# Three scan steps a group instead of four, with the output and state sums of a group inside the next group's second step

## The chip, the cores and the metric

The kernel runs on all 8 NeuronCores of one Trainium2 chip. Each core computes one of the 8 sequences of the batch; the cores share nothing. The metric is the device time of the slowest core in microseconds.

## The reference

Per sequence of 4096 positions and 1024 features, with 16 heads of 64:

```python
xn = layernorm(x)
q, k, v = xn @ W_q, xn @ W_k, xn @ W_v
aK, aC = sigmoid(xn @ Wg_K + bg_K), sigmoid(xn @ Wg_C + bg_C)
# per head, in order of time
C  = aC[:, None] * C
G  = aK[:, None] * G + outer(k, k @ C)
S  = outer(aK, aK) * S + outer(k, k)
C  = C + outer(q, v)
o  = q @ (S @ C - G)
out = x + concat(o) @ W_o + gelu(xn @ tern(W1).T + b1) @ tern(W2).T + b2
# tern(W): clip(round(W / mean|W|), -1, 1), taken at full matrix scale
```

## The kernel before, in words

The kernel has two stages. Stage A (about the first 1164 us) does the layer norm, the projections, the scan and the output projection, chunk by chunk: CH = 32 chunks c of 128 positions. In its shadow the two feed-forward matrices are made ternary in 64 tiles. Stage B does the feed-forward part; the change doesn't touch it.

The recurrence is done in chunked form. A chunk has two groups g of four pairs of heads, numbered n = 2c + g. A group takes four steps on TensorE, each a bundle of small matmuls:
- step a: U = K'Q (into banks pU) and B (banks pB). VectorE masks them into U_sb and B_sb.
- step b: pT = state x Xs + Kt x U_sb. VectorE multiplies it with PR into F_sb.
- step c: M (banks pU) from F_sb, masked by VectorE into M_sb, and W (banks pB), copied by ScalarE into Wn_sb.
- step d: the output in pT from the states, M_sb, V and Wn_sb, copied by ScalarE into attn; then the state sums in pB[0] and pS, which VectorE turns into the new states SCG (five operations).

So a chunk is eight steps s = 0 to 7, and behind each there is a gap that is filled with dense pieces, in an order written out by hand in gap_units: "g" is half of a gate product (index 0 for K, 1 for C), followed on ScalarE by Exp into e_scr and, once both halves are there, by a softplus (Ln) into spK or spC; "cum" is a prefix sum over the chunk as a matmul on spK or spC, followed by two Exps; "q" and "k" are quarters of a projection for two chunks; "v" and "wo" are halves; "col" is one matmul whose result decay (VectorE) turns into SS; "f1" belongs to the feed-forward part and fills the last two chunks. The pieces for chunk c + 1 are made in chunk c. All pieces go by turns into two PSUM banks, pD[0] and pD[1]: a piece waits until the piece two places before it has been emptied by ScalarE (for "col": by decay on VectorE).

Every engine works its own list in order. ScalarE's order in a slot s is: its part of the step, a late softplus, the copies of the gap's pieces, one operation for a weight tile, and rstd for the layer norm in odd chunks at s = 0 and 2:

```python
if late is not None:
    softplus(late)
for u in gaps[s]:
    evict(u)
    if u[0] == "g" and u[3] == 1:
        late = u
if tern_at.get((c, s), 64) < 64:
    sums(tern_at[(c, s)])
elif tern_at.get((c, s), 64) > 64:
    from_int(tern_at[(c, s)] - 65)
```

The slots for weight tiles are in tern_slots: nine in two chunks. In the first half of stage A a slot takes the sum of |W| of a tile (sums, 64 slots), in the second half a tile is scaled and rounded on VectorE (to_int), converted on ScalarE (from_int) and clipped on VectorE. Tiles are loaded by SyncE into two buffers, one slot ahead; SyncE too works in order, so a load stands behind the transpose of xn (turn_xn) in slots 1 and 3 of odd chunks, which waits for norm on VectorE. Kt and Zt are transposes of IAKp and IRZ, made by DMA. The weights come in by GpSimd's queue at the start, in the order of wnames.

## Time and profile before

| | |
|---|---|
| median of 3 runs | 2037.98 us (2034.76 to 2236.71) |
| profiled execution | 2036.05 us |
| its span on the slowest core | 2034.5 us (others from 2017.2) |
| TensorE matmul busy | 1908.0 us, 94% |
| VectorE, ScalarE busy | 810.9 us (40%), 887.2 us (44%) |
| mean granted clock of TensorE | 0.983 of full speed |
| step a of chunk 0; end of the last piece of stage A | 82.2 us; about 1164 us |

The busy share of the matmul engine counts pipelined matmuls with modelled ends, so what it waits for says more than what it is busy with. The profile gives for each idle time of an engine the instruction whose result ended it. The granted clock is the share of 2.4 GHz that TensorE was given.

### The profile page before, as it was taken

To read this page: it belongs to the slowest core of one execution; us is meant where nothing else is said; L and a number is where in the kernel's file an instruction comes from. 1 tells how busy PE (TensorE), PEld (TensorE's weight loads), DVE (VectorE), ACT (ScalarE), POOL (GpSimd) and SP (SyncE) were. 2 spreads that over 40 slices of the span, in tenths; PEclk is the share of its full clock that TensorE was granted. 3 is DMA by queue.
4 is the path that set the end of the run, shared out by engine and by line. 5 is a ranking of instruction groups with operands and counts; after the bars stand their busy time and mean duration, and the time that the engine had idled before them with its cause. 6 is when DMAs were issued, how large, how long until landed. Compare 5 with 4: busy or idle time off the path is not lost.

```text
span 2034.5 us, 45862 instructions; the slowest of 8 cores (2017.2 to 2034.5 us)
## 1 busy us (share of the span) xinstructions
PE 1908.0 (94%) x18096; PEld 1233.7 (61%) x18096; DVE 810.9 (40%) x1435; ACT 887.2 (44%) x1672; POOL 42.8 (2%) x43
## 2 busy tenths in 40 slices
PE   3789999999999999988999999999999999999999
PEld 1456556665666456645665766666666666666664
DVE  1255556565567676766675321111111101111110
ACT  3255666566555656565655332222222222222220
POOL 1000000000000000000000000000000000000000
PEclk8889999999999999999999999999999999999999
DMA  9944455344544665565548961111211121111111
GB/s 166 192 128 137 121 141 138 110 124 136 151 121 136 171 188 146 137 171 147 141 114 143 165 177 54 51 63 63 63 63 63 63 63 37 48 63 53 53 53 42
DMA packets 227847, 223.41 MB, mean 110 GB/s; under 512 B 172564, under 2 KB 172724, under 8 KB 227640
## 3 DMA queue, kind: packets, MB, share of 16 engines
q1 hardware_dynamic: 221256, 207.38, 38.3%
q0 software_dynamic: 6384, 13.11, 4.1%
q8 instruction: 150, 2.46, 0.5%
q14 instruction: 57, 0.47, 0.1%
HBM read 142.33 MB, written 49.28 MB: 94 GB/s over the span
## 4 chain that ended last, share of the span: by engine, by line
PE 77%; ACT 6%; DMA 6%; issue 4%; SPq 3%; DVE 3%; another core or an unknown queue 0%; ACTq 0%; POOL 0%; DVEq 0%; POOLq 0%
PE pD L562 12%; PE pD L758 11%; PE pB L740 10%; PE pU L740 10%; PE pD L543 9%; PE pS L758 5%; PE pT L758 5%; PE pD L593 4%; DMA wstage<-w 2%; DMA wq_sb<-wq 2%; SPq L267 2%; PE pD L558 1%; ACT spC L819 1%; PE pD L571 1%; ACT wstage L832 1%
## 5 line engine op out<-in xcount | busy, mean ns | idle before, releaser
L898 ACT ACTIVATE h_fm<-pU,b_sb 128x256 bf16<-128x256 f32 x240 | 113.7, 474 | 482.2 <-PE pU L740 482.2
L740 PE MATMUL pU<-xn_fm,W1T 128*128 128x256 bf16 x1920 | 229.8, 273 | 3.1 <-ACT h_fm L898 3.1
L740 PE MATMUL pB<-xn_fm,W1T 128*128 128x256 bf16 x1920 | 230.3, 273 | 0.0
L740 PEld LDWEIGHTS pU<-xn_fm,W1T 128*128 128x128 bf16 x1920 | 188.1, 98 | 28.4 <-issue 3.4
L740 PEld LDWEIGHTS pB<-xn_fm,W1T 128*128 128x128 bf16 x1920 | 188.4, 98 | 22.4
L898 ACT ACTIVATE h_fm<-pB,b_sb 128x256 bf16<-128x256 f32 x240 | 113.7, 474 | 96.1 <-PE pB L740 96.1
L800 ACT ACTIVATE e_scr<-pD 128x512 f32<-128x512 f32 x128 | 76.3, 597 | 153.0 <-PE pD L562 151.6
L1113 DVE TENSOR_TENSOR outB_sb<-pT,xB_sb 128x512 f32<-128x512 f32 x16 | 11.1, 691 | 320.9 <-PE pT L758 320.9
L562 PE MATMUL pD<-wv_sb,xn_fm 128*128 128x512 bf16 x512 | 122.5, 383 | 13.5 <-ACT V_tm L794 6.7
L562 PE MATMUL pD<-wgc_sb,xn_fm 128*128 128x512 bf16 x512 | 132.2, 405 | 0.0
L952 DVE TENSOR_TENSOR M_sb<-pU,consts_s 128x512 bf16<-128x512 f32 x128 | 82.4, 685 | 117.1 <-PE pU L651 117.1
L543 PE MATMUL pD<-xn_fm,wq_sb 128*128 128x256 bf16 x1024 | 123.0, 278 | 6.2 <-DMA wq_sb<-wq 3.7
L593 PE MATMUL pD<-wo_sb,attn 128*128 128x512 bf16 x512 | 118.3, 379 | 6.4 <-ACT V_tm L794 5.9
L543 PE MATMUL pD<-xn_fm,wk_sb 128*128 128x256 bf16 x1024 | 119.5, 276 | 4.2 <-DMA wk_sb<-wk 4.2
L562 PE MATMUL pD<-wgk_sb,xn_fm 128*128 128x512 bf16 x512 | 122.2, 382 | 0.0
L758 PE MATMUL pD<-W2Ta,h_fm 128*128 128x512 bf16 x512 | 115.7, 379 | 0.0
L543 PEld LDWEIGHTS pD<-xn_fm,wq_sb 128*128 128x128 bf16 x1024 | 98.6, 99 | 21.4 <-issue 8.4
L543 PEld LDWEIGHTS pD<-xn_fm,wk_sb 128*128 128x128 bf16 x1024 | 98.8, 99 | 19.6 <-issue 4.4
L952 DVE TENSOR_TENSOR U_sb<-pU,consts_s 128x512 bf16<-128x512 f32 x128 | 82.0, 681 | 62.2 <-PE pU L606 61.2
L1113 DVE TENSOR_TENSOR outB_sb<-pD,xB_sb 128x512 f32<-128x512 f32 x32 | 22.1, 692 | 198.9 <-PE pD L758 198.9
L1094 DVE TENSOR_TENSOR xB_sb<-xB_sb,yp_sb 128x1024 f32<-128x1024 f32 x32 | 39.1, 1222 | 130.6 <-DMA yp_sb<-ypart 130.5
L562 PEld LDWEIGHTS pD<-wgc_sb,xn_fm 128*128 128x128 bf16 x512 | 52.5, 103 | 62.4 <-issue 13.2
(137 smaller groups left out, 2943.8 us busy)
## 6 DMA issues: line engine op xcount, KB each, us to landing
wstage<-w SPq DMA_DIRECT2D x128, 512.0 KB, 4.9
x_sb<-x SPq DMA_DIRECT2D x32, 512.0 KB, 4.5
xB_sb<-x SPq DMA_DIRECT2D x32, 512.0 KB, 5.8
y<-outB_sb SPq DMA_DIRECT2D x32, 512.0 KB, 3.0
ypart<-out_sb SPq DMA_DIRECT2D x32, 256.0 KB, 3.9
w1scr<-wout SPq DMA_DIRECT2D x32, 256.0 KB, 5.2
w2scr<-wout SPq DMA_DIRECT2D x32, 256.0 KB, 5.0
yp_sb<-ypart SPq DMA_DIRECT2D x32, 256.0 KB, 5.4
```

The source lines that it names most:

```text
L267: e.dma_start(w2_piece(f, 0, D), dw2s[:, 128 * f:128 * (f + 1)], transpose=True).then_inc(q_w2t, 16)
L543: mm = e.matmul(out[:, 256 * b:256 * (b + 1)], w[:, D * k + 128 * j:D * k + 128 * (j + 1)], xn_fm[cc % 2][:, 256 * k:256 * (k + 1)], start ...
L558: e.matmul(out[:, :], sel[u[2]], bias[:, 512 * h:512 * (h + 1)], start=True, stop=False, skip_group_check=True)
L562: mm = e.matmul(out[:, :], xn_fm[(cc // 2) % 2][:, at:at + 128], W[n][:, D * k + 512 * h:D * k + 512 * (h + 1)], start=(kind == "v" and k ...
L593: mm = e.matmul(out[:, :], attn[cc % 2][:, 128 * k:128 * (k + 1)], W["wo"][:, D * k + 512 * h:D * k + 512 * (h + 1)], start=(k == 0), stop ...
L740: mm = e.matmul(f1_banks[fc % 4][:, 0:256], w1_piece(fc, k), xn_fm[t % 2][:, 256 * k:256 * (k + 1)], start=(k == 0), stop=(k == 7), skip_g ...
L758: mm = e.matmul(f2_banks[r][:, :], h_fm[p % 2][:, at:at + 128], w2_piece(fc, 512 * (r % 2), 512), start=(fc == 0), stop=(fc == 31), skip_g ...
L800: e.activation(e_scr[:, 512 * h:512 * (h + 1)], src[:, :], AF.Exp, scale=-1.0).then_inc(s_ev, 1)
L898: e.activation(h_fm[p % 2][:, 256 * fc:256 * (fc + 1)], f1_banks[fc % 4][:, 0:256], AF.Gelu, bias=b1_sb[:, fc:fc + 1]).then_inc(s_h, 1)
L952: return e.tensor_tensor(four(dst, 128), four(src[:, :], 128), mask[:, None, :].to_broadcast([128, 4, 128]), ALU.mult)
L1094: e.tensor_tensor(xc, xc, yp_sb[:, (m % 2) * D:(m % 2 + 1) * D], ALU.add).then_inc(s_half, 1)
L1113: e.tensor_tensor(outB[:, (m % 2) * D + at:(m % 2) * D + at + 512], f2_banks[r][:, :], xB[:, (m % 4) * D + at:(m % 4) * D + at + 512], ALU ...
```

## The change

A group has three steps, a, b and c, and a chunk has six slots and six gaps. What step d did for group n - 1 is now done inside step b of group n: out_of_states (two bundles) between the two halves of step b, out_of_chunk (M, Wn and the state sums) behind them. The output goes to pU[0] instead of pT and the G part of the state sums to pU[1] instead of pB[0]; so step c, which writes pU next, waits for the output's copy (s_Oe) and for the first state operation (s_Gst). U_sb has two buffers, PR one. On VectorE the states of group n - 1 are made behind F of group n. The gaps are written anew for six places; "col" of chunk c is now made in chunk c, gap 0, and decay follows F in slot 1. A softplus is done right behind its second Exp, except in slots 1 and 4. Before the first chunk K comes ahead of Q (wk is loaded before wq), and V of chunk 0 is made in gap 1 of chunk 0. The transposes of W1 by SyncE get a table of their own, and the last group's output stands bare behind the loop.

```diff
@@ -28,16 +28,18 @@
     gc = [("g", n, 1, 0), ("g", n, 1, 1)]
     cum = [[("cum", n, g, h) for h in range(2)] for g in range(2)]
     v = [("v", n, 0), ("v", n, 1)]
-    col = [("col", n)]
+    col = [("col", c)]
     wo = [("wo", c - 1, 0), ("wo", c - 1, 1)]
     q = [("q", i, u) for u in range(4)]
     k = [("k", i, u) for u in range(4)]
     if c % 2 == 0:
-        gaps = [gk, gc + cum[0][0:1], [v[0], cum[0][1]], [v[1], cum[1][0]], wo + cum[1][1:2],
-                q[0:2] + col, q[2:3], q[3:4]]
+        gaps = [gk + col, gc + cum[0][0:1], v + cum[0][1:2], [wo[0], cum[1][0], wo[1], cum[1][1]],
+                q[0:2], q[2:4]]
     else:
-        gaps = [k[0:2], k[2:4], gk, [gc[0], cum[0][0], gc[1], cum[0][1]], [v[0], cum[1][0]],
-                [v[1], cum[1][1]], wo[0:1] + col, wo[1:2]]
+        gaps = [k[0:2] + col, k[2:4], gk, [gc[0], cum[0][0], gc[1], cum[0][1]],
+                [v[0], cum[1][0], v[1], cum[1][1]], wo]
+    if c == 0:
+        gaps[1] = gaps[1] + [("v", 0, 0), ("v", 0, 1)]
 
     def there(u):
         if u[0] in ("q", "k"):
@@ -48,11 +50,9 @@
         return [("f1", f) for f in range(a, b)]
 
     if c == CH - 2:
-        return [[u for u in g if there(u)] for g in gaps[:5]] + [ffn(0, 3) + col, ffn(3, 6), ffn(6, 9)]
+        return [[u for u in g if there(u)] for g in gaps[:4]] + [ffn(0, 4), ffn(4, 8)]
     if c == CH - 1:
-        return [ffn(9, 13), ffn(13, 17), ffn(17, 21), ffn(21, 25), ffn(25, 29), ffn(29, 32),
-                wo[0:1], wo[1:2]]
-
+        return [ffn(8, 12) + col, ffn(12, 17), ffn(17, 22), ffn(22, 27), ffn(27, 32), wo]
     return [[u for u in g if there(u)] for g in gaps]
 
 
@@ -60,8 +60,8 @@
     out = [("tp", cc, h) for cc in range(2) for h in range(2)]
     out += [("g", 0, 0, 0), ("g", 0, 0, 1), ("cum", 0, 0, 0), ("cum", 0, 0, 1)]
     out += [("g", 0, 1, 0), ("g", 0, 1, 1), ("cum", 0, 1, 0), ("cum", 0, 1, 1)]
-    out += [("q", 0, u) for u in range(4)] + [("k", 0, u) for u in range(4)]
-    return out + [("v", 0, 0), ("v", 0, 1), ("col", 0)]
+    out += [("k", 0, u) for u in range(4)] + [("q", 0, u) for u in range(4)]
+    return out
 
 
 class Dense:
...
 
 def tern_slots(CH):
 
-    where = [(c, s) for c in range(CH) for s in ((1, 2, 6, 7), (1, 2, 3, 5, 7))[c % 2]]
+    where = [(c, s) for c in range(CH) for s in ((0, 1, 2, 3, 5), (1, 2, 3, 5))[c % 2]]
     return {w: j for j, w in enumerate(where[:129])}
...
-    wnames = ["wgk", "wgc", "wq", "wk", "wv", "wo"]
+    wnames = ["wgk", "wgc", "wk", "wq", "wv", "wo"]
...
-            PR = [sbA("PR%d" % i, [128, D], BF16) for i in range(2)]
+            PR = sbA("PR", [128, D], BF16)
...
-            U_sb = sbA("U_sb", [128, 2 * 512], BF16)
+            U_sb = [sbA("U_sb%d" % i, [128, 2 * 512], BF16) for i in range(2)]
...
-                e.wait_ge(q_w["wk"], 16)
+                e.wait_ge(q_w["wq"], 16)
...
+                w1_at = {(CH - 3, 2): [(0, 0)], (CH - 3, 3): [(0, 1)], (CH - 3, 4): [(0, 2)],
+                         (CH - 3, 5): [(0, 3), (0, 4)], (CH - 2, 0): [(0, 5)], (CH - 2, 1): [(0, 6), (0, 7)],
+                         (CH - 2, 2): [(1, 0), (1, 1)], (CH - 2, 3): [(1, 2)], (CH - 2, 4): [(1, 3)],
+                         (CH - 2, 5): [(1, 4), (1, 5), (1, 6), (1, 7)]}
...
-                    for s in range(8):
+                    for s in range(6):
                         if ln is not None and s in (1, 3):
                             turn_xn(ln + s // 2)
                             if ln + 2 + s // 2 < CH:
                                 load_x(ln + 2 + s // 2)
                         if c == 0 and s == 5:
                             store_xn(1)
-                        if c == CH - 3 and s >= 2:
-                            load_w1(0, s - 2)
-                        elif c == CH - 2 and s < 2:
-                            load_w1(0, s + 6)
-                        elif c == CH - 2:
-                            load_w1(1, s - 2)
-                        if c % 2 == 0:
-                            if s == 3 and c + 1 < CH:
-                                turn_kp(c + 1)
-                            if s == 5:
-                                if c + 1 < CH:
-                                    turn_z(c + 1)
-                            if s == 6 and c > 0:
-                                store_yp(c - 1)
-                        else:
-                            if s == 5 and c + 1 < CH:
-                                turn_kp(c + 1)
-                                if (c + 3) // 2 < NT - 2:
-                                    store_xn((c + 3) // 2)
-                            if s == 6 and c + 1 < CH:
-                                turn_z(c + 1)
+                        if c == CH - 2 and s == 0:
+                            after_tern(left)
+                        for half, k in w1_at.get((c, s), ()):
+                            load_w1(half, k)
+                        if s == 3 + c % 2 and c + 1 < CH:
+                            turn_kp(c + 1)
+                        if s == 4 + c % 2 and c + 1 < CH:
+                            turn_z(c + 1)
+                        if c % 2 == 0 and s == 4 and c > 0:
+                            store_yp(c - 1)
+                        if c % 2 == 1 and s == 4 and c + 1 < CH and (c + 3) // 2 < NT - 2:
+                            store_xn((c + 3) // 2)
...
-                        e.wait_ge(s_Gst, n)
+                        e.wait_ge(s_Wn, n)
...
+                def out_of_states(n):
+
+                    c, g = divmod(n, 2)
+                    for i in range(4):
+                        for q in range(2):
+                            o = pU[0][64 * q:64 * (q + 1), 128 * i:128 * (i + 1)]
+                            e.matmul(o, state(4 * g + i, q, 1), half(F_sb, q, i), start=(i == 0),
...
+                def out_of_chunk(n):
+
+                    c, g = divmod(n, 2)
+                    for i in range(4):
+                        for q in range(2):
...
+                            mm = e.matmul(pU[0][64 * q:64 * (q + 1), 128 * i:128 * (i + 1)],
+                                          Wn_sb[:, wn:wn + 64], blk(U_sb[n % 2], q, i), start=False,
...
+                    mm.then_inc(s_O, 1)
+                    e.wait_ge(q_zt[c % 2], 16 * (c // 2 + 1))
+                    for i in range(4):
+                        for q in range(2):
...
+                            e.matmul(pU[1][64 * q:64 * (q + 1), 64 * i:64 * (i + 1)], kt,
+                                     Wn_sb[:, wn:wn + 64], start=(i == 0), stop=(i == 3),
+                                     tile_position=(0, 64 * q), skip_group_check=True)
+                            e.matmul(pS[64 * q:64 * (q + 1), 64 * i:64 * (i + 1)], kt, kt,
...
+                    mm.then_inc(s_ST, 1)
+
                 def step_b(c, g):
                     n = 2 * c + g
-                    if n > 0:
-                        e.wait_ge(s_Oe, n)
-                    if c > 0:
+                    if n > 1:
                         e.wait_ge(s_st, n - 1)
                     for i in range(4):
                         for q in range(2):
@@ -632,20 +668,27 @@
                                      state(4 * g + i, q, 0), half(Xs[c % 2], q, 4 * g + i),
                                      start=(i == 0), stop=False, tile_position=(64 * q, 64 * q),
                                      skip_group_check=True)
+                    e.wait_ge(s_Um, n + 1)
+                    if n > 0:
+                        out_of_states(n - 1)
                     e.wait_ge(q_kt[c % 2], 16 * (c // 2 + 1))
-                    e.wait_ge(s_Um, n + 1)
                     for i in range(4):
                         for q in range(2):
                             at = 128 * (4 * g + i) + 64 * q
                             mm = e.matmul(pT[64 * q:64 * (q + 1), 128 * i:128 * (i + 1)],
-                                          Kt[c % 2][:, at:at + 64], blk(U_sb, q, i),
+                                          Kt[c % 2][:, at:at + 64], blk(U_sb[n % 2], q, i),
                                           start=False, stop=(i == 3), tile_position=(0, 64 * q),
                                           skip_group_check=True)
                     mm.then_inc(s_TF, 1)
+                    if n > 0:
+                        out_of_chunk(n - 1)
 
                 def step_c(c, g):
                     n = 2 * c + g
                     e.wait_ge(s_F, n + 1)
+                    if n > 0:
+                        e.wait_ge(s_Oe, n)
+                        e.wait_ge(s_Gst, n)
...
-                def step_d(c, g):
-                    n = 2 * c + g
...
-                    for s in range(8):
-                        (step_a, step_b, step_c, step_d)[s % 4](c, s // 4)
+                    for s in range(6):
+                        (step_a, step_b, step_c)[s % 3](c, s // 3)
                         for u in gaps[s]:
                             piece(u)
+                e.wait_ge(s_Mm, NG)
+                e.wait_ge(s_Wn, NG)
+                e.wait_ge(s_st, NG - 1)
+                out_of_states(NG - 1)
+                out_of_chunk(NG - 1)
...
-                def step_d(n):
+                def output(n):
                     g = n % 2
                     e.wait_ge(s_O, n + 1)
-                    e.activation(attn[(n // 2) % 2][:, 512 * g:512 * (g + 1)], pT[:, :],
+                    e.activation(attn[(n // 2) % 2][:, 512 * g:512 * (g + 1)], pU[0][:, :],
                                  AF.Copy).then_inc(s_Oe, 1)
...
                 late = None
                 for c in range(CH):
                     gaps = gap_units(c, CH)
-                    for s in range(8):
-                        n = 2 * c + s // 4
-                        if s % 4 == 2:
+                    for s in range(6):
+                        n = 2 * c + s // 3
+                        if s % 3 == 2:
                             step_c(n)
-                        elif s % 4 == 3:
-                            step_d(n)
+                        elif s % 3 == 1 and n > 0:
+                            output(n - 1)
                         if late is not None:
                             softplus(late)
                             late = None
                         for u in gaps[s]:
                             evict(u)
                             if u[0] == "g" and u[3] == 1:
-                                late = u
+                                if s % 3 == 1:
+                                    late = u
+                                else:
+                                    softplus(u)
                         if tern_at.get((c, s), 64) < 64:
                             sums(tern_at[(c, s)])
                         elif tern_at.get((c, s), 64) > 64:
                             from_int(tern_at[(c, s)] - 65)
                         if first_ln(c, CH) is not None and s in (0, 2):
                             rstd(first_ln(c, CH) + s // 2)
+                output(NG - 1)
...
+                    e.wait_ge(s_ev, dense.ev[("q", c // 2, 3)])
...
-                def step_d(c, g):
-                    n = 2 * c + g
+                def states(n):
+                    c, g = divmod(n, 2)
...
                     e.wait_ge(s_ST, n + 1)
-                    e.tensor_tensor(sumst[:, 512:768], pB[0][:, 256:512], SCG[:, at + 512:at + 768],
+                    e.tensor_tensor(sumst[:, 512:768], pU[1][:, 0:256], SCG[:, at + 512:at + 768],
...
-                decay(0)
                 for c in range(CH):
                     nxt = c + 1 < CH
                     ln = first_ln(c, CH)
-                    for s in range(8):
-                        (step_a, step_b, step_c, step_d)[s % 4](c, s // 4)
+                    for s in range(6):
+                        n = 2 * c + s // 3
+                        (step_a, step_b, step_c)[s % 3](c, s // 3)
+                        if s == 1:
+                            decay(c)
+                        if s % 3 == 1 and n > 0:
+                            states(n - 1)
                         if ln is not None and s in (0, 2):
                             stats(ln + s // 2)
                         elif ln is not None and s in (1, 3):
                             norm(ln + s // 2)
-                        if c % 2 == 0:
-                            if s == 3 and nxt:
-                                of_k(c + 1)
-                            elif s == 5 and nxt:
-                                of_c(c + 1)
-                            elif s == 6 and nxt:
-                                decay(c + 1)
-                        else:
-                            if s == 5 and nxt:
-                                of_k(c + 1)
-                            elif s == 6 and nxt:
-                                of_c(c + 1)
-                            elif s == 7 and nxt:
-                                decay(c + 1)
+                        if s == 3 + c % 2 and nxt:
+                            of_k(c + 1)
+                        if s == 4 + c % 2 and nxt:
+                            of_c(c + 1)
                         tern(c, s)
+                states(NG - 1)
```

## Rows read from the trace of the kernel before

**Rows 1.** Waits of the matmul engine over the whole span: us, times, longest us.

```profile
PE pD L571 <- ACT spK L819: 25.4, 15, 3.8
PE pD L571 <- ACT spC L819: 16.6, 15, 2.1
...
PE pD L558 <- DVE SS L947: 9.2, 15, 0.7
...
PE pD L562 <- ACT V_tm L794: 6.7, 15, 0.5
...
PE pD L593 <- ACT V_tm L794: 5.9, 13, 0.6
...
PE pD L558 <- ACT e_scr L800: 3.7, 11, 0.7
```

**Rows 2.** Windows of five and of eight chunk pairs, columns as named.

```profile
223.93:551.80 327.87, 309.06 (x3731) 194.55 (x3732) 193.77 (x361) 202.85 (x391) 11.55 (x10) 1.00 0.48 130
551.80:1095.07 543.27, 504.21 (x5968) 314.80 (x5969) 371.50 (x714) 321.47 (x544) 18.26 (x16) 0.98 0.56 146
```

**Rows 3.** Waits on spK in those two windows, the first window first.

```profile
PE pD L571 <- ACT spK L819: 2.2, 5, 0.9
...
PE pD L571 <- ACT spK L819: 17.4, 7, 3.8
```

**Rows 4.** Timeline of the matmul engine, one odd chunk: start, us, idle before.

```profile
386.09 0.40 PE L606 MATMUL pU<-Xs,IAKp 64*128 64x128 bf16 x8
...
399.19 0.25 PE L677 MATMUL pT<-F_sb,SCG 64*64 64x128 bf16 x2
...
400.71 0.39 PE L558 MATMUL pD<-bias,consts_s 128*128 128x512 bf16 x1
...
404.44 0.38 PE L558 MATMUL pD<-bias,consts_s 128*128 128x512 bf16 x1 [0.31 <-ACT e_scr L800]
...
419.65 0.40 PE L606 MATMUL pU<-Xs,IAKp 64*128 64x128 bf16 x8
```

**Rows 5.** The same view of two chunks of the second half.

```profile
739.52 0.38 PE L571 MATMUL pD<-consts_s,spK 128*128 128x128 bf16 x4 [1.67 <-ACT spK L819]
...
740.42 1.89 PE L562 MATMUL pD<-wgc_sb,xn_fm 128*128 128x512 bf16 x8
...
806.06 0.38 PE L571 MATMUL pD<-consts_s,spK 128*128 128x128 bf16 x4 [1.67 <-ACT spK L819]
...
806.96 3.57 PE L562 MATMUL pD<-wgc_sb,xn_fm 128*128 128x512 bf16 x8
```

**Rows 6.** Timeline of ScalarE in the same odd chunk.

```profile
400.45 1.06 ACT L832 ACTIVATE wstage<-wstage 128x1024 f32<-128x1024 f32 x1 [0.49 <-DMA wstage<-w]
...
402.46 1.14 ACT L819 ACTIVATE spK<-e_scr,cbias 128x1024 bf16<-128x1024 f32 x1
403.69 0.60 ACT L800 ACTIVATE e_scr<-pD 128x512 f32<-128x512 f32 x1
```

**Rows 7.** Timeline of VectorE, around that chunk and in a late one.

```profile
384.43 0.42 DVE L983 TENSOR_TENSOR sumst<-pB,SCG 128x256 f32<-128x256 f32 x1 [1.85 <-PE pS L711]
...
386.04 0.42 DVE L994 TENSOR_TENSOR SCG<-sumst,ERst 128x256 bf16<-128x256 f32 x1
...
391.11 0.69 DVE L968 TENSOR_TENSOR F_sb<-pT,PR 128x512 bf16<-128x512 f32 x1 [0.52 <-PE pT L640]
391.71 0.80 DVE L918 TENSOR_SCALAR xn_tm<-x_sb,lnkeep 128x1024 bf16<-128x1024 f32 x1
...
862.25 0.81 DVE L918 TENSOR_SCALAR xn_tm<-x_sb,lnkeep 128x1024 bf16<-128x1024 f32 x1 [0.21 <-ACT lnkeep L827]
...
872.47 0.75 DVE L1000 TENSOR_SCALAR wstage<-wstage,colst 128x1024 f32<-128x1024 f32 x1 [4.27 <-DMA wstage<-w]
```

**Rows 8.** The chain that ended last, in order of time, at the start.

```profile
72.50 17.85 DMA Kt<-IAKp
...
96.63 0.33 PE pU L651 x8
```

More of the change, by code:

```diff
@@ L412, in sync_a @@
                             left = tern_at[(c, s)]
-                        if c == CH - 2 and s == 0:
-                            after_tern(left)
-                        if c == CH - 2 and s == 7:
-                            load_w1(1, 6)
-                            load_w1(1, 7)
+                        if c == CH - 2 and s == 5:
                             e.wait_ge(q_scr[0], 16 * 32)
@@ L621, in step_a @@
                     mm.then_inc(s_B, 1)
+                def out_of_states(n):
[4 more added lines that the diff above has]
+                            e.matmul(o, state(4 * g + i, q, 1), half(F_sb, q, i), start=(i == 0),
+                                     stop=False, tile_position=(64 * q, 64 * q), skip_group_check=True)
+                            e.matmul(o, state(4 * g + i, q, 2), half(Xs[c % 2], q, 4 * g + i), start=False,
+                                     stop=False, tile_position=(64 * q, 64 * q), skip_group_check=True)
@@ L957, in step_a @@
                     e.wait_ge(s_U, n + 1)
-                    masked(U_sb[:, 0:512], pU[0], maski)
-                    masked(U_sb[:, 512:1024], pU[1], maski).then_inc(s_Um, 1)
+                    masked(U_sb[n % 2][:, 0:512], pU[0], maski)
+                    masked(U_sb[n % 2][:, 512:1024], pU[1], maski).then_inc(s_Um, 1)
                     e.wait_ge(s_B, n + 1)
@@ L967, in step_b @@
                     e.wait_ge(s_TF, n + 1)
-                    e.tensor_tensor(F_sb[:, :], pT[:, :], PR[c % 2][:, 512 * g:512 * (g + 1)],
+                    e.tensor_tensor(F_sb[:, :], pT[:, :], PR[:, 512 * g:512 * (g + 1)],
                                     ALU.mult).then_inc(s_F, 1)
```

62 lines of the change are left out of this document (19 added, 43 removed).

## The prediction

> **What bounds the kernel now.** I read the waits of the matmul engine first, because it is busy for 94% of the span and nothing else comes near that. In the scan stage (about 82 to 1164 us) it stands still only for a few things [rows 1]: the prefix sums wait for a softplus (25.4 and 16.6 us in 15 waits each), a gate product waits for the bank of the column sums (9.2 us) or for an Exp (3.7 us), and a piece waits for ScalarE to empty a bank behind a softplus (6.7 and 5.9 us). That is 67.5 us in all. No scan step waits for another scan step after chunk 0: the masks, F, the output copy and the states are covered by the dense pieces today. So the deeper overlap that the change makes has nothing of its own to win. What can win is the new place of the softplus, and what can lose is the new place of everything that ScalarE does before it empties a bank.
>
> Then the lengths: from one even chunk to the next but one, 327.87 us for five pairs, 65.6 each, in the first half (|W| sums), and 543.27 us for eight, 67.9 each, in the second (rounding of the weights) [rows 2]. One odd chunk in detail lasts 33.56 us (386.09 to 419.65 [rows 4]). In the second half the softplus wait is longer because the queue on ScalarE stands behind a rounding whose weight tile hasn't landed: 4.27 us on VectorE in one chunk [rows 7]. And a wait has a second price: after 1.67 us the next gate product took 3.57 us in one chunk, the 1.2 GHz level, and 1.89 us in another, the 2.4 GHz level: 1.7 us more or nothing [rows 5]. So I count it half the time for waits near 2 us.
>
> **Removed and unchanged.** The matmuls are the same in number and shape. Step d (1.52 us, from 399.19 to 400.71 [rows 4]) goes into step b of the next group. Two borders a chunk between dense and scan work go; pauses shorter than the 0.31 us of one such wait [rows 4] mostly aren't listed, so a border costs 0 to 0.3 us. I take 0.2 each, 0.4 us a chunk.
> The softplus is now done right behind its Exp, except in the gap after a step b. In odd chunks the K gates fall in gap 2, so their softplus is done before gap 3 asks for it, and that of the C gates before gap 4. Both waits go: spK (2.2 us in five, so 0.4 in the first half, and 17.4 in seven, 2.5, in the second [rows 3]) and spC (16.6 in 15, 1.1 [rows 1]). The column sums move ahead and their bank is freed by the decay, now right behind F: the wait on SS (9.2 in 15, 0.6 us an even chunk [rows 1]) goes, since two pieces lie between.
>
> **Even chunks, added.** I walk them. After step c ScalarE does the cumulative Exps, a weight tile (1.06 us), Wn and then the late softplus (1.14 us [rows 6]) before it empties v0; a bank comes free 0.75 us after its copy starts (403.69 to 404.44 [rows 4, 6]). The cumulative piece behind v0 and v1 waits 0.7 us. In gap 3 only a cumulative piece of 0.3 us stands between wo0 and wo1, which share a bank: 0.6 us, with the weight tile in between. Against this 1.5 us go (SS 0.6, the two V_tm waits 0.45 each [rows 1]). Sum: -1.5 + 1.3 - 0.4 = -0.6 us, times 15: **-9 us**.
> On the banks: e_scr costs 0.3 us today in exactly such an order, gc0, cum, gc1 [rows 1, 4]. The Trainium skill (Perfetto Trace Analysis, Matmuls) says that independent matmul groups should rotate through different PSUM banks so that one bank is emptied beside the next group; by it the new gap orders, with two banks and a 0.3 us piece between two long ones, are a step back, and without that loss this sum would be 9 us better.
>
> **Odd chunks, added.** This is the step that decides. The K gates' last product ended 13.10 us into the chunk (386.09 to 399.19 [rows 4]); now 0.3 us of column sums and the 1.52 us of step d lie ahead of it: 14.9. Then step a 0.55, gc0 1.95, a cumulative piece 0.3: gc1 could start at 17.8. It needs the bank of gc0, and ScalarE does ahead of that copy: Exp of gk1 (15.1 to 15.8), softplus to 16.9, weight tile of slot 2 to 18.0, the two small rstd operations to 18.5, then the copy, bank free at 19.3. So a wait of **1.5 us** at least takes the place of the softplus wait.
> The weight tile may be late. The transfer is issued by SyncE behind the transpose of xn, which waits for norm. Norm started 5.6 us into the chunk [rows 7], behind F. Now F starts at 5.9 (5.0 plus 0.3 plus 0.57 for the part of the output ahead of it), and decay (as long as F, 0.6) and the five state operations (384.43 to 386.38, 1.95 [rows 7]) stand ahead of norm: 9.1. From norm to the landed tile it took 8.7 us (391.71 to 400.45 [rows 6, 7]) at most; so 17.8, one us after ScalarE gets there: wait **2.5**. I take 2.0 for the first half, between the two. In the second half VectorE must round first. There norm to landed tile was 10.2 us in one of the two longest waits (862.25 to 872.47 [rows 7]) and is taken 2 us shorter, 8.2, where the wait on spK was 1.67 instead of 3.8; so the rounding starts at 17.3 to 19.3; 0.7 for it, 1.05 for ScalarE's pass, 0.5 and 0.75 as above: gc1 at 20.3 to 22.3, a wait of 2.5 to 4.5 us, about 0.6 more than the same chunk waits today. Mean 3.4. Queued behind the waiting rounding on VectorE are the U and B masks of group 1; step b asks for them some 5 us later, so they cost nothing. In gap 4 v1 waits 0.7 us for v0's bank, behind the weight tile and the output copy.
> First half: -0.4 - 0.3 - 1.1 + 2.0 + 0.7 - 0.4 = +0.5 us, times 7: **+4 us**; half of seven slow products at 1.7: **+6 us**. Second half: -2.5 - 0.3 - 1.1 + 3.4 + 0.7 - 0.4 = -0.2, times 8: **-2 us**, and the slow products there stay, as the waits are as long.
>
> **Start.** Step a of chunk 0 no longer waits for wv and starts earlier. But step b needs Kt. Its transpose was issued at 72.50 and landed 17.85 us later, in the stream of weights [rows 8]; now K is there first and the issue comes at about 62.5, behind two loads of x in the same queue. If it flows at once it lands at 80.5; if it gets its turn only when x has landed, at about 90. Behind it now stand gc, a cumulative piece and V of chunk 0, 8.2 us, where step c started at 96.6 [rows 8]. So the start gives -6 to +3 us; I take **-1**.
> The Trainium skill (DMA: Bandwidth & Descriptors, Queues, rings and completion order) says that a DMA engine goes round between its queues packet by packet and takes the descriptors of one ring in order. By it Kt stays behind x and the start is at the +3 end. No row here shows the order within the queue.
> Xs waits for Q only now, and IAKp no longer does; covered. The W1T loads are bunched (16 in ten slots, before in fourteen); their one wait was 0.3 us and the first product on them comes three steps later: nothing. **End:** the last output is now bare, with wo(31) waiting for its copy: +1 us (0.5 to 2).
>
> **Sum.** -9 + 4 + 6 - 2 - 1 + 1 = -1 us on the 2036.05 us of the profiled execution (span 2034.5): 2035. That execution lies 2 us under the median of the runs, 2037.98, so in runs about 2036: no change that a measurement of this kernel can tell (2% is 40 us).
>
> **Rivals.**
> (1) The weight tile is never late and the clock holds. For it: five of five first-half waits on spK were under 1 us. Against: the tile's request moves back 3 us. First half 7 x (-1.8 + 1.5 + 0.7 - 0.4) = 0; second 8 x (-3.9 + 1.5 + 0.7 - 0.4) = -17; four slow products given back at 1.7: -7; even -9, start -6, end +1: -38, **2000 us**.
> (2) Nothing replaces the removed waits, as the added depth leaves slack I don't see: -67.5 and the slow products -7: **1963 us**. Against it stands the order of ScalarE's queue.
> (3) Slower: the bare wait for gc0's bank reaches 3.5 us in every odd chunk and takes the clock down each time. It decides from the point where a tile lands later than 9.5 us after norm. First half 7 x (-1.8 + 3.5 + 0.7 + 1.7) = +29, second +8 (slow products where there were none), even and borders -3, start +3: +37, **2073 us**.
> (4) VectorE becomes late: in odd chunks the four operations of of_c (2.6 us with the last) now come behind the M mask in the last step, some 0.7 us ahead of the next step a, which wants the last of them. If 1 us more stands there, with clip and rounding also moved: +15, **2051 us**. For it: VectorE is at seven tenths in the second half (371.50 of 543.27 us [rows 2]); against: my walk still leaves room.
>
> **Chances.** Forecast 0.56 (own range 2020 to 2052), rival 1 0.20, rival 2 0.05, rival 3 0.10, rival 4 0.09. The range 2000 to 2062 leaves out rival 2, the far half of rival 1 and most of rival 3. Faster by over 2% (below 1997): rival 2 and a quarter of rival 1, 0.10; within 2%: 0.86. Slower by over 2% (above 2079): only the tail of rival 3, 0.04.
>
> **What would show it.** In the waits of the matmul engine: spK and spC gone as releasers of L571; in their place the second gate product of C waiting for e_scr, about 1.5 to 2.5 us times 7 and 2.4 to 4.5 times 8. If that row stays under 10 us in all, the central step is wrong and rival 1 holds. The SS row gone; V_tm rows near 20 us instead of 12.6. The odd chunk 33 to 35 us in the first half, even chunks half a us shorter. Slow gate products in more than six odd chunks: the clock step. For the start: whether Kt lands at 80 or at 90. A new row on Kn, Oe, Gst or F in steps a or c would make my claim wrong that the scan itself stays hidden.

## The result, and the profile after

The changed kernel took 2026.14 us (median of 5 runs), the kernel before 2036.19 us beside it: ratio 0.9951 [0.9932, 0.9971]. That is 10 us less, inside the forecast range and within the 2% of "no change". Below, "before" and "after" are these two kernels.

The waits of the matmul engine in the kernel after, over the whole span (us, times, longest us):

```profile
PE pD L550 <- ACT e_scr L803: 38.3, 15, 5.3
...
PE pD L585 <- ACT out_sb L817: 12.0, 15, 0.9
PE pD L554 <- ACT V_tm L797: 11.5, 15, 0.9
PE pD L563 <- ACT V_tm L797: 7.9, 13, 0.7
...
PE pT L678 <- DMA Kt<-IAKp: 4.7, 1, 4.7
PE pD L571 <- DMA W1T<-w1scr: 4.1, 1, 4.1
```

In the chunks the waits on spK, spC and SS [rows 1] are gone. In their place the second gate product of C waits for the Exp that empties its bank, once in each odd chunk, and pieces wait for the copies of V and of wo. These four rows make 69.7 us. The six of before made 67.5, but 4.2 of that is one wait on spK and one on spC ahead of chunk 0 (2.1 us each), and these two are still there: so 63.3 us became 69.7. The waits changed their names, and their sum didn't fall. No row on F, Oe or Gst came up. In chunk 0 alone step a now waits once for Xs (1.6 us) and once for ERKn (1.7 us), which the prediction calls Kn. Other single waits are new or grown as well: in chunk 0 those for Kt (3.3 before), for e_scr (2.1) and for a transpose of xn (3.5, before 0.2), at the end W1T (0.3 before) and W2Ta (3.3). That for wv (6.1) is gone.

The windows over the same ten and sixteen chunks as [rows 2]:

```profile
222.01:543.99 321.98, 301.56 (x3732) 194.41 (x3732) 192.53 (x360) 204.78 (x390) 10.57 (x10) 1.00 0.48 132
543.99:1074.88 530.89, 491.61 (x5969) 314.38 (x5968) 368.74 (x713) 322.24 (x544) 16.91 (x16) 0.98 0.54 148
```

Length comes first, then the busy time of the matmul engine, of its weight loads, of VectorE, ScalarE and GpSimd, then the granted clock, the DMA share and GB/s. Against 327.87 and 543.27 us the chunks lost 5.9 and 12.4 us, 18.3 together, and TensorE's busy time itself fell by 7.5 us (309.06 to 301.56) in the first window with the same matmuls. So what was won is not in any row of waits. Some 7 us of it were lost outside the windows (span 2034.5 to 2023.4 us), most of it in the last two chunks (+6.5 us together).

How the new wait arises, in a chunk of the first half; ScalarE's timeline, then that of the matmul engine:

```profile
396.27 0.60 ACT L803 ACTIVATE e_scr<-pD 128x512 f32<-128x512 f32 x1 [1.29 <-PE pD L554]
396.96 1.15 ACT L822 ACTIVATE spK<-e_scr,cbias 128x1024 bf16<-128x1024 f32 x1
398.08 1.06 ACT L835 ACTIVATE wstage<-wstage 128x1024 f32<-128x1024 f32 x1
...
399.13 0.28 ACT L827 ACTIVATE lntmp<-lnkeep,cbias 128x1 f32<-128x1 f32 x1
399.50 0.20 ACT L830 ACTIVATE lnkeep<-lntmp 128x1 f32<-128x1 f32 x1
399.64 0.60 ACT L803 ACTIVATE e_scr<-pD 128x512 f32<-128x512 f32 x1
```

```profile
398.61 0.39 PE L563 MATMUL pD<-consts_s,spK 128*128 128x128 bf16 x4
400.39 0.38 PE L550 MATMUL pD<-bias,consts_s 128*128 128x512 bf16 x1 [1.39 <-ACT e_scr L803]
```

ScalarE doesn't wait between 396.27 and 399.64: Exp, softplus, weight tile, rstd, and only then the copy that the gate product needs. The bank is free 0.75 us after that copy starts. In a chunk of the second half the tile is late as well. VectorE, ScalarE, matmul engine:

```profile
726.93 0.75 DVE L1008 TENSOR_SCALAR wstage<-wstage,colst 128x1024 f32<-128x1024 f32 x1 [3.41 <-DMA wstage<-w]
```

```profile
728.85 1.15 ACT L842 ACTIVATE wout<-wstage,cbias 128x1024 bf16<-128x1024 f32 x1 [2.37 <-DMA w1scr<-wout]
```

```profile
731.16 0.59 PE L550 MATMUL pD<-bias,consts_s 128*128 128x512 bf16 x1 [3.79 <-ACT e_scr L803]
731.53 3.38 PE L554 MATMUL pD<-wgc_sb,xn_fm 128*128 128x512 bf16 x8
```

The rounding has waited 3.41 us for its tile, and ScalarE's pass, which could start when the rounding ends (727.68), starts 1.17 us later still, when the store of an earlier tile has left the output buffer. Behind the 3.79 us wait the product takes 3.38 us in place of 1.89; the granted clock over it is 0.55, so much of it ran at the 1.2 GHz level.

### The profile page after: what moved, and what is told of

It is laid out like the page before. It is cut to its first block, busy times and chain, and to the rows that moved or that the text cites. A ratio compares the mean times of both kernels' runs of the same rounds, so it can differ in the third digit from the quotient of the medians.

```text
span 2023.4 us, 45769 instructions; the slowest of 8 cores (2005.1 to 2023.4 us)
## 1 busy us (share of the span) xinstructions
PE 1889.6 (93%) x18096; PEld 1234.8 (61%) x18096; DVE 805.7 (40%) x1435; ACT 890.2 (44%) x1672; POOL 40.0 (2%) x43
## 4 chain that ended last, share of the span: by engine, by line
PE 78%; DMA 7%; ACT 5%; SPq 5%; issue 3%; DVE 2%; another core or an unknown queue 0%; ACTq 0%; POOL 0%; DVEq 0%; POOLq 0%
PE pD L761 11%; PE pD L554 10%; PE pD L535 10%; PE pB L743 10%; PE pU L743 10%; PE pT L761 6%; PE pS L761 5%; PE pD L585 5%; DMA wstage<-w 3%; DMA wk_sb<-wk 2%; SPq L380 2%; PE pD L550 1%; SPq L267 1%; PE pT L667 1%; PE pT L678 1%
## 5 line engine op out<-in xcount | busy, mean ns | idle before, releaser
L554 PE MATMUL pD<-wv_sb,xn_fm 128*128 128x512 bf16 x512 | 118.3, 379 | 11.6 <-ACT V_tm L797 11.5
L960 DVE TENSOR_TENSOR M_sb<-pU,consts_s 128x512 bf16<-128x512 f32 x128 | 82.3, 684 | 69.8 <-PE pU L694 69.7
L976 DVE TENSOR_TENSOR F_sb<-pT,PR 128x512 bf16<-128x512 f32 x64 | 44.2, 691 | 147.2 <-PE pT L678 147.2
L550 PE MATMUL pD<-bias,consts_s 128*128 128x512 bf16 x128 | 51.2, 400 | 48.4 <-ACT e_scr L803 38.3
```

What stands on the lines that cost most here:

```text
L550: e.matmul(out[:, :], sel[u[2]], bias[:, 512 * h:512 * (h + 1)], start=True, stop=False, skip_group_check=True)
L554: mm = e.matmul(out[:, :], xn_fm[(cc // 2) % 2][:, at:at + 128], W[n][:, D * k + 512 * h:D * k + 512 * (h + 1)], start=(kind == "v" and k ...
L960: return e.tensor_tensor(four(dst, 128), four(src[:, :], 128), mask[:, None, :].to_broadcast([128, 4, 128]), ALU.mult)
L976: e.tensor_tensor(F_sb[:, :], pT[:, :], PR[:, 512 * g:512 * (g + 1)], ALU.mult).then_inc(s_F, 1)
```

## The experiments

Each ratio is to the kernel before, run on the same chip in the same session; the medians of before were 2047.47 us in the first session (e1 to e4), 2040.24 in the second (e5 to e8) and 2040.02 in the third (e9, e10). Short names: "tile moved" is the weight tile of slot 2 of odd chunks taken in slot 0.

### e1_slot: the kernel after, tile moved

```
-    where = [(c, s) for c in range(CH) for s in ((0, 1, 2, 3, 5), (1, 2, 3, 5))[c % 2]]
+    where = [(c, s) for c in range(CH) for s in ((0, 1, 2, 3, 5), (0, 1, 3, 5))[c % 2]]
```

> The changed kernel with one slot for a weight tile moved: in odd chunks slots 0, 1, 3, 5 instead of 1, 2, 3, 5. My theory says that the second gate product of C waits (38.3 us in 15 waits) because ScalarE has the weight tile of slot 2 ahead of the copy that frees the bank, and in the second half because that tile is late. Then with the tile in slot 0 the chain ahead of the copy is Exp, softplus and rstd, and the wait falls to about 0.4 us each, 5 to 8 us in all, the slow products behind it go, and the time is 1985 to 1997 us. The rival, that the wait belongs to the order of the pieces and the softplus itself (0.3 us piece between two products that share a bank), leaves at least 20 us of it, and 2012 us or more. A second rival: the tile waits move with the slot, to VectorE and ScalarE in slot 0, and show as new waits of the matmul engine for K_fm or the output copy; then 2010 to 2026.

Measured 1993.94 us, ratio 0.9746 [0.9717, 0.9775]. The wait and the windows:

```profile
PE pD L571 <- DMA W1T<-w1scr: 10.7, 1, 10.7
PE pD L550 <- ACT e_scr L803: 10.1, 15, 0.7
```

```profile
218.48:534.62 316.14, 297.92 (x3692) 194.41 (x3732) 192.22 (x360) 203.84 (x390) 10.57 (x10) 1.00 0.54 135
534.62:1040.00 505.38, 477.02 (x5906) 311.18 (x5970) 370.38 (x713) 321.51 (x544) 16.89 (x16) 1.00 0.61 156
```

The same number of tiles, and 28.2 us of waits are gone; all fifteen left are 0.67 us. So the wait was the tile in front of the copy, by its own time and by its lateness. The windows are 31.4 us shorter: some 23 us are the waits in them, and most of the rest is slow products that stood behind them (7.0 us of gate products alone). The transposes of W1 are now late by 10.7 us.

### e2_late: the kernel after, every softplus late

```
-                                if s % 3 == 1:
-                                    late = u
-                                else:
-                                    softplus(u)
+                                late = u
```

> The changed kernel with every softplus late again (in the next slot, as before the change). If the new place of the softplus is what removed the waits on spK and spC, they come back at 0.4 to 2.5 and about 1 us each in odd chunks, partly in place of the wait on e_scr: 2034 to 2046 us. If the placement is neutral, because the same operations stand in the same queue of ScalarE, the sum of waits is the same 70 us and the time stays within 3 us of 2026.

Measured 2060.01 us, ratio 1.0064 [1.0041, 1.0088], slower than expected.

```profile
PE pD L563 <- ACT spK L822: 54.8, 15, 6.5
```

```profile
233.87:564.22 330.35, 306.15 (x3731) 195.01 (x3731) 188.74 (x360) 204.99 (x390) 10.57 (x10) 0.99 0.46 129
564.22:1109.97 545.75, 499.77 (x5970) 315.77 (x5970) 364.18 (x713) 322.40 (x544) 16.91 (x16) 0.97 0.53 144
```

With the merged steps the K gates end 14.6 us into an odd chunk (381.51 to 396.11 in after) where it was 13.1 [rows 4], and a late softplus stands behind the late tile: 54.8 us where before waited 25.4. Three steps without the soon softplus lose.

### e3_start: the kernel after with the old start

```
-    wnames = ["wgk", "wgc", "wk", "wq", "wv", "wo"]
+    wnames = ["wgk", "wgc", "wq", "wk", "wv", "wo"]
```

(and V of chunk 0 among the first pieces, Q ahead of K).

> The changed kernel with the old start: wq loaded and Q made ahead of K, V of chunk 0 in the first pieces. I priced the start of the change at -1 us (-6 to +3); in the two traces chunk 1 begins at 119.0 before and 119.6 after. So this should be 2023 to 2029 us, as after. The rival: the start gave a real gain that the wait for xn hides in one trace; then 2030 or more.

Measured 2032.43 us, ratio 0.9924 [0.9894, 0.9954]; after has 0.9951 [0.9932, 0.9971]. The intervals overlap, so no difference is shown. The time in us would speak for the rival, but the kernel before was 11 us slower too beside e3_start (2047.47 us) than beside the result (2036.19), so only the ratios can be compared. Chunk 1 starts at 121.6 us here, 119.6 in after and 119.0 in before.

### e4_before_soon: the kernel before, softplus soon in odd chunks

```
-                                late = u
+                                if c % 2 == 1:
+                                    softplus(u)
+                                else:
+                                    late = u
```

> The kernel before, with four steps and eight gaps, with one edit: in odd chunks the softplus is done right behind its Exp. It tells the share of the softplus from that of the merged steps. By my account the softplus waits go (42 us) and waits for e_scr of about 1 to 3 us a chunk come in their place (25 to 35 us): 2022 to 2034. If the merged steps (0.5 us a chunk by fewer borders) are the whole gain, the time stays at 2033 to 2040. If the softplus is the whole gain, it is 2022 to 2028 and equals the changed kernel.

Measured 2023.75 us, ratio 0.9894 [0.9867, 0.9921]: this line alone gives at least what the whole change gives. The twin of the changed kernel on the same chip, e3_start, has 0.9924, and these two intervals overlap.

```profile
PE pD L558 <- ACT e_scr L800: 21.4, 15, 3.0
...
PE pD L558 <- DVE SS L950: 9.2, 15, 0.7
```

```profile
218.54:547.33 328.79, 304.08 (x3691) 195.34 (x3732) 194.10 (x361) 202.99 (x390) 11.51 (x10) 0.99 0.48 129
547.33:1076.72 529.39, 488.85 (x5905) 314.07 (x5970) 371.70 (x715) 321.24 (x544) 18.22 (x16) 0.99 0.57 150
```

The wait moves from spK and spC to e_scr here too, but it is 21.4 us, not 38.3: with four steps norm, behind which the tile is requested, started 5.6 us into the chunk [rows 7]; in after it starts at 8.8 (381.51 to 390.33), forecast 9.1.

### e5_w1: e1_slot with another table for W1T

```
-                w1_at = {(CH - 3, 2): [(0, 0)], (CH - 3, 3): [(0, 1)], (CH - 3, 4): [(0, 2)],
...
+                w1_at = {(CH - 3, 2): [(0, 0), (0, 1)], (CH - 3, 3): [(0, 2), (0, 3)],
+                         (CH - 3, 4): [(0, 4), (0, 5)], (CH - 3, 5): [(0, 6), (0, 7)],
...
```

(the first half of W1T two by two in chunk 29, the second in chunk 30; in chunk 31 one f1 product moves from gap 1 to gap 3).

> The moved slot (1994 us) and the transposes of W1 spread by another table: two in each slot from slot 2 of chunk 29 on, and the first product on the second half of W1 one place later. With the slot moved alone, the matmul engine waits 10.7 us for them in chunk 31, which lasts 50.3 us. If the transposes only started late, 6 to 10 us of that go: 1984 to 1989 us. If they are bound by what the DMA engines can move (they follow each other without a pause), it gives 0 to 3 us: 1991 to 1995.

Measured 1983.95 us, ratio 0.9721 [0.9682, 0.976]. The W1T wait is gone, chunk 31 lasts 37.49 us in place of 50.27, and stage B starts at 1108.71 instead of 1122.61. So the transfers were started too late; they aren't too many.

### e6_order: e5_w1 with two long pieces, then two short ones

```
-        gaps = [gk + col, gc + cum[0][0:1], v + cum[0][1:2], [wo[0], cum[1][0], wo[1], cum[1][1]],
+        gaps = [gk + col, gc + cum[0][0:1], v + cum[0][1:2], wo + cum[1],
```

(in odd chunks likewise gc + cum[0] and v + cum[1]; a late softplus comes behind the gap's first copy).

> The same, and the gaps in another order: the two long pieces first and the two prefix sums behind them, and in slot 2 of even chunks the first copy ahead of the late softplus. It tests whether the waits for out_sb, V_tm and e_scr (42 us in 58 waits, 0.6 to 0.9 us each) are those of a 0.3 us piece between two long pieces on one bank. If so, each falls by 0.3 to 0.6 us, even chunks to 30.7 and odd ones to 31.1 us: 1963 to 1974 us. If ScalarE's weight tile is what holds the copies back, the waits only change their names, and the time stays within 5 us of the kernel with the other table.

Measured 1980.66 us, ratio 0.9704 [0.967, 0.9738].

```profile
PE pD L564 <- ACT V_tm L798: 18.5, 28, 0.8
...
PE pD L564 <- ACT e_scr L804: 13.2, 16, 2.4
PE pD L564 <- ACT out_sb L818: 10.8, 15, 0.7
```

42.5 us of waits on ScalarE, 2.4 of them a single one in chunk 0 that e5_w1 has too, in a row of its own. So 40.1 us stand against the 42.2 of e5_w1 (V_tm 12.3 and 7.8, out_sb 12.0, e_scr 10.1), and the windows are 2.4 us shorter (819.2 against 821.6). Now the short piece (L564) waits and not the long one. The engine needs 0.3 us for a short piece and ScalarE 0.75 to free a bank; the order moves this, and two banks don't remove it. It is the fastest kernel of all, by no more than its interval.
The Trainium skill (Perfetto Trace Analysis, Matmuls) advises to rotate independent groups through different PSUM banks. Here both orders rotate alike over two, and the waits are 42.2 and 40.1 us: the order between long and short, for which the prediction named 9 us, is worth about 2.

### e7_before_both: the kernel before, softplus soon and tile moved

```
-    where = [(c, s) for c in range(CH) for s in ((1, 2, 6, 7), (1, 2, 3, 5, 7))[c % 2]]
+    where = [(c, s) for c in range(CH) for s in ((1, 2, 6, 7), (0, 1, 3, 5, 7))[c % 2]]
```

(with the edit of e4_before_soon).

> The kernel before, four steps and eight gaps, with the softplus right behind its Exp in odd chunks (2024 us) and the tile of odd slot 2 moved to slot 0. It shows what the merged steps are worth with the queue of ScalarE in order in both: the changed kernel with the moved slot has chunks of 31.7 and 31.45 us. If the merging saves two borders of 0.26 us and the wait on SS, chunks here are 32.3 to 32.7 us and the time 2003 to 2010 us. If the merging is worth nothing, it is 1990 to 1997.

Measured 2003.14 us, ratio 0.982 [0.9787, 0.9854].

```profile
216.63:541.44 324.81, 308.53 (x3731) 194.97 (x3731) 194.32 (x361) 203.15 (x390) 11.56 (x10) 1.00 0.49 130
541.44:1061.79 520.35, 494.06 (x5969) 311.99 (x5969) 370.28 (x715) 319.95 (x544) 18.28 (x16) 1.00 0.60 153
```

This is the partner of e5_w1 with four steps. Over the whole span its waits on bank and SS rows are about as long (e_scr 10.2, SS 9.3, V_tm 11.2 and 5.7, IAKp 6.8: 43.2 us against 42.2), and yet its windows are 23.6 us longer, 0.9 us a chunk.

### e8_request: the kernel after, the tile only requested earlier

```
+                        early = c % 2 == 1 and s == 1 and (c, s) in tern_at
+                        if early:
+                            after_tern(left)
+                            left = tern_at[(c, s)]
```

(SyncE asks for the tile of slot 2 ahead of the transpose of xn; ScalarE's order is untouched).

> The changed kernel with its slots; only SyncE's order in slot 1 of odd chunks is turned: the weight tile is requested ahead of the transpose of xn that waits for norm. It divides the wait for e_scr: what belongs to the late tile goes, what belongs to the queue of ScalarE stays. I expect the first half unchanged at 1.3 to 1.4 us a wait and the second half down from 3.2 to about 1.5: e_scr 20 to 24 us instead of 38, some slow products gone, 2008 to 2016 us. If the tile isn't late because of its place behind norm, the wait stays at 35 us or more and the time at 2023 to 2029.

Measured 1997.27 us, ratio 0.9794 [0.9756, 0.9833], faster than expected.

```profile
PE pD L554 <- ACT e_scr L807: 19.0, 15, 1.3
```

Fifteen waits of 1.3 us remain, and no gate product behind them is slow. So of the 38.3 us half was the lateness of the tile (19.3) and half ScalarE's order (19.0), of which 8.9 go when the tile is out of the way too (10.1 in e1_slot).

### e9_switch and e10_again: the price of changing the tile shape

e7_before_both had left open what the 0.9 us are. e10_again is e5_w1 unchanged, as a partner on the same chip; e9_switch only has the two bundles of out_of_states behind the Kt bundle and not ahead of it:

```
-                    if n > 0:
-                        out_of_states(n - 1)
                     e.wait_ge(q_kt[c % 2], 16 * (c // 2 + 1))
...
+                    if n > 0:
+                        mm = out_of_states(n - 1)
                     mm.then_inc(s_TF, 1)
```

> This is the kernel with the tile moved and the W1T table, with one change: inside step b of group n the Kt bundle (tiles 128*64) stands ahead of the two bundles of out_of_states (tiles 64*64) instead of behind them. The same matmuls; step b changes its tile shape twice more per group, four times a chunk. Theory (a change of tile shape costs 0.10 us each: Xs,SCG took 0.15 us to a Kt bundle and 0.056 to its own kind, a gate product 1.82 us ahead of step a and 1.73 ahead of a dense product): +0.40 us a chunk, 10.1 us over the 26 chunks of the two windows (316.3 to 320.3 and 505.3 to 511.7) and +12.6 us in all, ratio to the kernel that it is made from 1.006. F starts some 0.45 us later and has more room than that. Rival (changes of shape are free where the engine is kept fed, and the merged steps gain by something else, as fewer waits): the windows stay within 1 us and the time within 2 us of that kernel's. Second rival (the later F delays step c): a new wait on F in step c, more than 13 us slower.

> The kernel with the tile moved and the W1T table once more, unchanged, as the partner of the run beside it on the same chip: windows of 316.3 and 505.3 us within 0.5 us, ratio to the kernel before 0.972 within 0.004 by every theory.

Measured 1994.19 us, ratio 0.9769 [0.9719, 0.9819], against 1982.31 us, ratio 0.9716 [0.9667, 0.9765]. The windows of e9_switch, then of e10_again:

```profile
217.34:537.53 320.19, 303.05 (x3691) 195.75 (x3730) 191.02 (x360) 204.30 (x390) 10.54 (x10) 1.00 0.52 133
537.53:1049.27 511.74, 484.54 (x5906) 313.15 (x5970) 368.67 (x713) 321.89 (x544) 16.88 (x16) 1.00 0.61 157
```

```profile
215.65:531.89 316.24, 301.54 (x3731) 194.38 (x3731) 192.18 (x360) 203.96 (x390) 10.55 (x10) 1.00 0.51 135
531.89:1036.88 504.99, 482.53 (x5969) 311.12 (x5968) 370.41 (x713) 321.79 (x544) 16.88 (x16) 1.00 0.63 158
```

+3.95 and +6.75 us, 10.7 where 10.1 was expected for 104 more changes of tile shape, all between 64*64 and 128*64: 0.10 us each. There is no new row on F. The ratios' intervals overlap, so the windows carry this finding; the medians, 11.9 us apart, agree with it.

## Why the prediction was right, and where not

Both windows together, in us, show the three parts and how they depend on each other:

| | softplus late | softplus soon | soon, tile moved |
|---|---|---|---|
| four steps | 871.1 (before) | 858.2 (e4) | 845.2 (e7) |
| three steps | 876.1 (e2) | 852.9 (after) | 821.2 (e10) |

Read downwards, three steps in place of four lose 5 us, win 5 or win 24: only with the tile out of the way is the merging worth much.

**The central step was right.** The waits change place in ScalarE's queue, and their sum doesn't fall (63.3 us to 69.7 in the chunks; the prediction's 67.5 counts two waits of 2.1 us that stand ahead of its scan stage). The wait of the second C gate product was to be 2.0 us in seven chunks and 3.4 in eight (41 us); it was 38.3. In the six first-half chunks behind chunk 1 it was 1.31 to 2.41 us, mean 1.7; in the seven from chunk 15 to 27 it was 2.49 to 3.85, mean 3.2. Chunk 1 had 5.27 (its tile was issued right ahead of another one and took 7.7 us) and the last 0.67. The floor of "1.5 us at least" was a little high: four of the waits were 1.31 to 1.44 us. V_tm came to 19.4 us against "near 20". The two causes that I named are both shown: with the tile requested earlier the wait is 19.3 us shorter (e8_request), and with the tile moved it is 8.9 us shorter still (e1_slot).

**The scan stayed hidden, right but for chunk 0.** From chunk 1 on, no row on F, Kn, Oe or Gst appeared in any kernel. In chunk 0 step a waits 1.6 us for Xs, which I had called covered, and 1.7 us for ERKn, and e3_start, with Q made first, has neither. Rival 4 (VectorE late) is out: the second window holds 368.74 us of VectorE against 371.50 before, and no scan step waits for it there.

**The border term was mis-sized.** "I take 0.2 each, 0.4 us a chunk": e7_before_both against e5_w1 gives 0.9 us a chunk. Of the 23.6 us in the two windows 18.4 are busy time (802.6 against 784.2), 2.7 are listed waits (40.1 against 37.4), and 2.5 are pauses too short to be listed. I had counted two borders and looked for their price among the pauses. Most of it is in the busy time, at each change of the tile shape. In the timeline of after, inside step b:

```profile
386.46 0.22 PE L621 MATMUL pU<-F_sb,SCG 64*64 64x128 bf16 x2
386.52 0.22 PE L623 MATMUL pU<-Xs,SCG 64*64 64x128 bf16 x2
386.67 0.41 PE L678 MATMUL pT<-U_sb,Kt 128*64 128x128 bf16 x8
386.91 0.39 PE L632 MATMUL pU<-M_sb,V_tm 128*64 128x128 bf16 x8
```

Two matmuls to the next of their shape take 0.06 us, and to another shape (386.52 to 386.67) 0.15. A removed step d goes dense, 64*64, 128*64, dense: three changes, six a chunk, 0.6 us. There are 518 changes in the windows of e7_before_both and 362 in those of e5_w1: 156 fewer, an estimated 16 us at the 0.10 of e9_switch, of the 18.4 us of busy time. That the changes to and from the dense pieces cost the same 0.10 is not shown by a run of its own, and neither is where the other 2 to 3 us of busy time go.
The Trainium skill (TensorEngine Tiling (Array Packing), Tiling Modes) says that changing the tiling mode, and not only the tile, drains TensorE. This case agrees in that a change costs time, 0.10 us in e9_switch; the draining itself no run shows.

This term accounts for the even chunks, forecast at -9 and measured at -12.4 us over the fourteen that can be compared (32.4 to 31.5 us each), while their listed waits fell by 0.14 us a chunk, forecast 0.2. With 0.9 the sum would even be -1.1 a chunk, 0.2 more than measured. It explains the second half's odd chunks too: -5.5 us over seven, forecast -2 over eight.

**The clock term was wrong.** I added 6 us for slow products behind the new waits of the first half. The C gate products before, then after:

```profile
L562 PE MATMUL pD<-wgc_sb,xn_fm 128*128 128x512 bf16 x512 | 132.2, 405 | 0.0
```

```profile
L554 PE MATMUL pD<-wgc_sb,xn_fm 128*128 128x512 bf16 x512 | 132.2, 405 | 0.0
```

The same total; in e5_w1 it is 123.5 and in e2_late 141.0. So slow gate products cost about 9 us before and after alike, in six odd chunks each: waits under 2.5 us in the first half brought none, and in the second half they were there already, as predicted. An odd chunk of the first half was forecast at +1.4 us, 0.9 of it this term; it gave -0.3 (-1.8 over six). With border and clock corrected the sum is 0.0, and the wait of 1.7 us in place of 2.0 is the rest.

**W1T was not nothing.** "and the first product on them comes three steps later: nothing" failed. SyncE's timeline in after, and the matmul engine's:

```profile
1080.00 18.07 SPq L380 DMA_TRANSPOSE W1T<-w1scr  x6
...
1104.47 12.49 SPq L380 DMA_TRANSPOSE W1T<-w1scr  x4
```

```profile
1121.42 1.86 PE L571 MATMUL pD<-xn_fm,W1T 128*128 128x256 bf16 x8 [4.09 <-DMA W1T<-w1scr]
...
1124.39 5.84 PE L571 MATMUL pD<-xn_fm,W1T 128*128 128x256 bf16 x40
...
1130.72 4.55 PE L571 MATMUL pD<-xn_fm,W1T 128*128 128x256 bf16 x40
```

Back to back a transpose holds SyncE for 3.0 us, so a bunch of them lands late: the wait is 4.1 us in after and 10.7 when stage A is faster. Chunks 29 to 31 together were 6.1 us longer: the wait grew by 3.8 us, and behind it the f1 products were slow, forty of their matmuls in 5.84 us (granted clock 0.77) and the next forty in 4.55 (1.00). In all chunk 31 has 2.7 us more of busy time than in e5_w1, which has the same matmuls and not the wait. Stage B was 1.4 us longer. I had named the move and hadn't multiplied it out against SyncE's list.

**The start** was forecast at -1 (-6 to +3); chunk 2 began 1.0 us later than before. Kt was to land at 80.5 or 90. SyncE's issue and the product that waited, in after:

```profile
60.98 1.55 SPq L321 DMA_TRANSPOSE Kt<-IAKp  x1
```

```profile
86.00 0.64 PE L678 MATMUL pT<-U_sb,Kt 128*64 128x128 bf16 x8 [4.73 <-DMA Kt<-IAKp]
```

From issue to landing it took 25 us, and it landed between the two times. Issued 11.5 us earlier than before (72.50 [rows 8]), it landed only 4.5 us earlier, and the start of chunk 1 didn't gain; e3_start agrees.
By the Trainium skill (DMA: Bandwidth & Descriptors, Queues, rings and completion order) Kt was to stay behind x, at the late end of 90; it came 4 us sooner, and no run shows the order within the queue.

**The rivals.** Rival 1 (tile never late, clock holds, 2000 us) didn't occur by itself, but e8_request makes it true, and then 0.9794, some 1994 us on the profiled 2036, comes out. Rival 3 needed 3.5 us in every odd chunk; three waits of fifteen reached it. Rival 2's cover doesn't exist: with the tile moved, 42 us of bank waits stay.

The total came within 10 us in part by luck, as the errors partly cancel: borders (-0.5 us a chunk, some -15 in chunks 1 to 29) and clock (-6) on one side, the end (+7) and the start (+2) on the other. That makes -12, where the miss is -10 us; the border of 0.9, which is 0.2 too much for an even chunk, is about the difference.

## What to carry to other kernels

Count a merged bundle by the changes of tile shape that it saves: here an estimated 0.10 us times six a chunk, hidden in the busy time. Count a late transfer by the list that its request stands in: here that was half of the new wait. When work is moved to the back of an engine's list, move the optional work (weight tiles) out of the way in the same edit; with that and the W1T table the change gives 2.8% instead of 0.5%. For a bunch of transfers, multiply their number by the time for which one of them holds the engine that issues it.

## What the runs showed of the hardware

A change of tile shape between 64*64 and 128*64 costs 0.10 us (e9_switch: 10.7 us for 104). DMA transposes of W1T held SyncE for 3.0 us each back to back (18.07 us for six). A wait of 3.79 us was followed by a gate product at 3.38 us in place of 1.89, at a granted clock of 0.55. In the kernels whose longest such wait is 1.3 us or less no gate product behind it was slow.
